# Softmax of three attention tiles: exponential per head on ScalarE, with bias and returned row sums

### Which function is being tuned?

```python
a = jnp.einsum('bnqh,bnkh->bnqk', q, k) * scale      # 16 images, 8 heads, 64 queries x 64 keys
a = a + relative_causal_reshape(pos_scores)
a = a + mask
a = jax.nn.softmax(a, axis=-1)
o = jnp.einsum('bnqk,bnkh->bqnh', a, v)
```

### What does the change do?

For tiles 3, 5 and 7 VectorE no longer subtracts the maximum from the tile: it scales the 8 maxima of each row by -1/8. ScalarE takes the exponential of each group of 64 keys by itself, with the scaled maximum as its bias, and writes the sum of the group's results into `srow`; VectorE's row sum is left out. The other five tiles are as before.

```diff
+BY_ROW = (3, 5, 7)
...
+        def whole(t):
+
+            return sum(n not in BY_ROW for n in range(t + 1))
...
             def exps(t):
-                act.wait_ge(S["shifted"], t + 1)
+                if t in BY_ROW:
+                    act.wait_ge(S["row_bias"], BY_ROW.index(t) + 1)
+                    rows = score[:, t % NS].rearrange("p n b j -> p (n b) j")
+                    for r in range(8):
+                        act.activation(rows[:, r], rows[:, r], ACT.Exp, bias=srow[:, 0, t, r:r + 1], scale=HD ** -0.5,
+                                       accum_out=srow[:, 1, t, r:r + 1]).then_inc(S["row_probs"], 1)
+                    return
+                act.wait_ge(S["shifted"], whole(t))
                 a = score[:, t % NS].rearrange("p n b j -> p (n b j)")
                 act.activation(a, a, ACT.Exp, scale=HD ** -0.5).then_inc(S["probs"], 1)
...
             def shift(t):
                 dve.wait_ge(S["row_max"], t + 1)
+                if t in BY_ROW:
+                    dve.tensor_scalar(srow[:, 0, t], srow[:, 0, t], -HD ** -0.5, None, ALU.mult).then_inc(S["row_bias"], 1)
+                    return
                 dve.tensor_tensor(probs_of(t), probs_of(t), srow[:, 0, t].unsqueeze(2).broadcast_to([P, 8, L]), ALU.subtract)\
                     .then_inc(S["shifted"], 1)
 
             def row_sum(t):
-                dve.wait_ge(S["probs"], t + 1)
+                if t in BY_ROW:
+                    return
+                dve.wait_ge(S["probs"], whole(t))
                 dve.reduce_sum(srow[:, 1, t], probs_of(t), AX.X).then_inc(S["prob_sum"], 1)
 
             def row_recip(t):
-                dve.wait_ge(S["prob_sum"], t + 1)
+                if t in BY_ROW:
+                    dve.wait_ge(S["row_probs"], 8 * (BY_ROW.index(t) + 1))
+                else:
+                    dve.wait_ge(S["prob_sum"], whole(t))
                 dve.reciprocal(srow[:, 2, t], srow[:, 1, t]).then_inc(S["prob_rsum"], 1)
```

More of the change, by code:

```diff
@@ L68, in tower @@
              "qkv_full", "q_ready", "k_ready", "k_ready_dve", "v_ready", "v_ready_act", "emb_full", "emb_ready",
-             "scores_full", "pos_ready", "qk_ready", "rel_added", "row_max", "shifted", "probs", "prob_sum",
+             "scores_full", "pos_ready", "qk_ready", "rel_added", "row_max", "shifted", "row_bias", "row_probs", "probs", "prob_sum",
              "prob_rsum", "normed", "probs_turned", "probs_t", "heads_full", "heads_t", "mixed_full", "h1_ready",
```

### What did one profiled run look like?

One profiled execution on the slowest core, in us unless ns is written; L12 is line 12 of the kernel. 1 busy time (PEld: TensorE's weight loads), 2 busy tenths in 40 slices (PEclk: granted clock), 3 DMA queues, 4 the chain that ended last, 5 costly groups with the idle time before them and its releaser, 6 DMA issues.

```text
span 229.8 us, 4357 instructions
## 1 busy us (share of the span) xinstructions
PE 207.3 (90%) x1538; PEld 158.0 (69%) x1544; DVE 160.6 (70%) x369; ACT 132.7 (58%) x233; POOL 79.2 (34%) x76
## 2 busy tenths in 40 slices
PE   7599899997747999799999999999999887889993
PEld 2247477766646888588888888888888464379973
DVE  4464673298898578978777777787886859794423
ACT  5273466887657587576767676767672233445520
POOL 0014973024256010834444353526242405370000
PEclk9999999999999999999999999999999999799999
DMA  6999404876770000232413323320200000000003
GB/s 173 322 342 282 191 0 91 178 146 136 143 231 0 3 0 3 79 111 62 121 60 127 76 107 74 109 93 0 93 0 0 3 1 0 0 3 0 0 3 91
DMA packets 28066, 19.84 MB, mean 86 GB/s; under 512 B 23696, under 2 KB 25040, under 8 KB 27920
## 3 DMA queue, kind: packets, MB, share of 16 engines
q1 hardware_dynamic: 28048, 19.61, 30.3%
HBM read 15.90 MB, written 3.70 MB: 85 GB/s over the span
## 4 chain that ended last, share of the span: by engine, by line
PE 70%; DVE 15%; DMA 5%; POOL 3%; issue 2%; ACT 2%; SPq 1%; DVEq 0%
PE banks L595 17%; PE banks L597 16%; PE banks L596 16%; DMA x_in<-x_cols 3%; PE banks L947 3%; PE banks L706 3%; PE banks L619 2%; DVE xn L1067 2%; DMA rel_sb<-rel_dram 2%; PE banks L609 2%; PE banks L969 2%; POOL rstd L293 1%; PE banks L757 1%; PE banks L603 1%; PE banks L849 1%
## 5 line engine op out<-in xcount | busy, mean ns | idle before, releaser
L488 ACT ACTIVATE banks<-banks,b 128x512 f32<-128x512 f32 x64 | 40.5, 663 | 18.5 <-PE banks L597 16.1
L1164 DVE TENSOR_TENSOR hid_lo<-banks,hid_hi 128x512 fp32r<-128x512 f32 x64 | 40.9, 681 | 0.0
L1173 DVE CAST hid_hi<-banks 128x512 fp32r<-128x512 f32 x32 | 21.9, 686 | 16.3 <-ACT banks L488 16.3
L320 POOL TENSOR_TENSOR w_lo<-raw,w_hi 128x1024 fp32r<-128x1024 f32 x8 | 19.2, 2401 | 27.2 <-ACT w_hi L499 26.0
L595 PE MATMUL banks<-xt_hi,w_hi 128*128 128x512 f32 x64 | 25.6, 401 | 1.0 <-DVE hid_lo L1164 0.9
L338 POOL TENSOR_TENSOR acc<-acc,scaled 128x512 f32<-128x512 f32 x15 | 19.4, 1296 | 18.3 <-DVE scaled L1219 18.1
L597 PE MATMUL banks<-xt_hi,w_lo 128*128 128x512 f32 x64 | 25.5, 398 | 0.0
L595 PE MATMUL banks<-hid_hi,w_hi 128*128 128x512 f32 x64 | 25.3, 396 | 0.0
L597 PE MATMUL banks<-hid_hi,w_lo 128*128 128x512 f32 x64 | 25.3, 396 | 0.0
L596 PE MATMUL banks<-hid_lo,w_hi 128*128 128x512 f32 x64 | 25.3, 395 | 0.0
L596 PE MATMUL banks<-xt_lo,w_hi 128*128 128x512 f32 x64 | 25.2, 394 | 0.0
(11 more groups left out here) (205 smaller groups left out, 424.2 us busy)
## 6 DMA issues: line engine op xcount, KB each, us to landing
raw<-moe SPq DMA_DIRECT2D x8, 512.0 KB, 4.9
comb_bc<-comb_dram SPq DMA_DIRECT2D x8, 512.0 KB, 4.3
m<-moe SPq DMA_DIRECT2D x1, 2060.0 KB, 8.8
rel_dram<-pos_sb SPq DMA_DIRECT2D x8, 256.0 KB, 3.2
rel_sb<-rel_dram SPq DMA_DIRECT2D x16, 128.0 KB, 3.9
x_in<-x_cols SPq DMA_DIRECT2D x2, 512.0 KB, 6.3
rel_dram<-pads SPq DMA_DIRECT2D x4, 256.0 KB, 6.8
qw<-qkv_w SPq DMA_DIRECT2D x1, 768.0 KB, 9.0
```

The source lines that it names most:

```text
L320: pool.tensor_tensor(w_lo[j][:], raw[j][:], w_hi[j][:].bitcast(F32), ALU.subtract)\
L488: act.activation(bank[ft][:], bank[ft][:], ACT.Silu, bias=b1[j][:, ft:ft + 1]).then_inc(S["silu"], 1)
L1164: dve.tensor_tensor(hid_lo[:, c, ft], bank[ft][:], hid_hi[:, c, ft].bitcast(F32), ALU.subtract)\
L1173: dve.tensor_copy(hid_hi[:, c, 2 * pair + 1], bank[2 * pair + 1][:]).then_inc(S["h_hi"], 1)
```

### What were the times without the change?

| what | value |
|---|---|
| time, median of 3 | 231.3 us (230.67 to 231.85) |
| profiled execution, own time | 231.68 us |
| its span in the trace | 229.8 us |
| PE busy | 207.3 us (90%) |
| DVE busy | 160.6 us (70%) |
| ACT busy | 132.7 us (58%) |
| POOL busy | 79.2 us (34%) |
| PE / DVE / ACT / POOL busy in 64 to 68 us | 2.17 / 3.86 / 2.42 / 2.08 us of 4.00 |

### What was expected?

The prediction took nearly full VectorE, with ScalarE waiting for it, to bound the end of attention, shifting everything after. Earlier pieces but longer ScalarE occupancy made the last copy 0.7 us late: 231.3 + 0.7 = 232.0 us, range 230.4 to 233.8.

### Faster or slower?

The edit hardly moved the run time (+0.46%).

| | before | changed | ratio |
|---|---|---|---|
| median of 11 executions each | 231.3 us (230.29 to 231.87) | 232.35 us (230.99 to 233.04) | 1.0046, 95% interval 1.0024 to 1.0068 |
| profiled execution, own time | 231.68 us | 231.06 us | |
| its span | 229.8 us | 229.2 us | |

The kernel became slower by about 1.05 us, half a per cent. The profiled execution of the changed kernel is among its fastest, and TensorE ran at full clock in it from beginning to end; that of before had one stretch at half clock. The two spans therefore can't be set against each other, but the stages can. One execution of the kernel with pieces for tile 7 only, 234.26 us, was over 1.5% above the fastest of that kernel and is left out of its ratio and count as slow.

What follows compares the result with a forecast made beforehand.

Steps and rivals of the forecast that it cites:

- the 0.7 us forecast for the tail of attention: End of attention, tile 7: last copy of turned probabilities starts at 75.55 instead of 74.88, 0.7 us later, delaying everything after.
- The cost of a piece: ScalarE, exponential of one key group with bias and returned sum: estimated 0.33 us each, 2.6 us a tile.
- ScalarE's queue at tile 7: Pieces start at 69.9 instead of 70.72, hold ScalarE until 72.5 instead of 71.25; last copy behind them starts at 75.55.
- the gain ahead of it: VectorE, three tiles: subtraction and row sum (0.69 us each) replaced by 0.2 us multiplication, some 1.1 us per tile; tile 5 returns half.
- The step that failed: TensorE at tile 7: claimed to wait for the last copy of turned probabilities, so its 0.7 us lateness reaches the total.

### Why the prediction came out right, and where its reasons did not

**The main cause.** The changed kernel is about 1 us slower. What can be accounted for of this is mostly that TensorE's clock falls in attention in more of its executions, and for a smaller part that attention itself is longer. The eight pieces of tile 3 (a piece is the exponential of one group of 64 keys with its returned sum) hold ScalarE for 2.65 us (56.47 to 59.12) where one exponential had held it 0.53. The turned probabilities of tile 2 come behind them, and TensorE sits idle 2.44 us for these instead of 0.22. In the one trace that caught it, the granted clock was at 1.2 GHz from 61 to 64.5 us right behind that idle stretch, and attention took 33.62 us instead of 32.53 and 32.69. Over all runs the mean granted clock was 0.986 or less in 18 of 33 executions of the changed kernel and in 13 of 77 of the kernel before. Eight matmuls of zeros in this one stretch, nothing else altered, brought that to 0 of 12, and the time to 231.54 us beside 231.51 before (ratio 1.0017, interval 0.9988 to 1.0046). The same kind of filler at tile 7 alone left it at 7 of 12, ratio 1.0030.

The Trainium skill, "TensorE: Matmul & The Clock Gate", section "What's actually happening", says that the clock of the array is set by how busy it has lately been, and names two states, 1.2 and 2.4 GHz; the trace agrees, with 0.52 of full clock from 61 to 64 us, behind the idle stretch, and 1.00 ahead of it.

**The size.** Pieces for tiles 3 and 5 alone shortened attention (from the first exponential of its softmax to the first Silu of the mixture) by 0.47 us, pieces for tile 7 alone lengthened it by 0.73; the changed kernel shows 0.15 and 0.31 us in its traces at full clock, all against the one trace of the kernel before. A fall of the clock costs 0.9 to 1.1 us, and comes in 18/33 - 13/77 = 0.38 more of the executions, if each low mean stands for one fall in attention: some 0.4 us on average. Together 0.5 to 0.7 us, at the lower end of the measured 0.55 to 1.57 us (the interval of the ratio times 231.3). What the measured median has beyond that is not accounted for.

**How firm this is.** In the three series of the changed kernel, its executions at 0.986 or less took on average 0.46, 1.44 and 1.26 us longer than its others. The line at 0.986 is a choice: at 0.991 the counts are 18 of 33, 26 of 77 for the kernel before, and 7 of 34 with filler in the stretch at tile 3, the same order with less between. The mean of all granted clocks needs no line: 0.9889, 0.9926 and 0.9934. The time of no single filled kernel is clear of the changed one. Taken together, the three ratios with tile 3's stretch filled, alone or with the others (1.0013, 1.0017, 0.9998) all lie below the four with it open and pieces at all three tiles (1.0046, 1.0035, 1.0037, 1.0030); their means are 0.0028 apart, some 0.65 us. On one and the same chip the count was 6 of 10 without filler and 1 of 10 with all three stretches filled; the 0 of 12 comes from another chip, on which the changed kernel was not run without filler.

**The forecast of 232.0 us, no change by half a per cent.** Measured 232.35, inside the range. That the total came out right is in part luck: of the 0.7 us forecast for the tail of attention the traces at full clock show 0.15 and 0.31, and the clock, which has no term in the sum, brought some 0.4.

**The cost of a piece** was put at 0.33 us without a row that priced the bias with the returned sum. At tile 7 it is 0.33 us from one piece to the next: an exponential of 0.33 and the reading of the sum, of 0.19, overlap. The Trainium skill, "ScalarE: Activation LUTs", section "What ACT_TABLE_LOAD costs", gives 280 ns and 0.833 ns a column for an activation whose bias is read from a tile; 64 columns make 333 ns by that; the trace agrees, with 0.33 us for most pieces of tile 7 and a mean of 346 ns for all 24.

**ScalarE's queue at tile 7** went as forecast, the pieces starting earlier and the copies behind them later: pieces from 69.75 us (said: 69.9), free at 72.42 (72.5), last copy at 75.47 (75.55). So did the gain ahead of it: the scaling takes 0.17 us (said: 0.2), and at tile 5 VectorE gives back 0.33 us in waiting for the sums (said: half of some 1.1).

**The step that failed** is that TensorE waits for this last copy, that of tile 7's turned probabilities, so that all of its lateness is passed on. TensorE stands still for it in neither kernel. Before the change the copy ended at 75.48 us, and TensorE, which was still turning the tokens for the mixture, began with it at 75.89; after it, the copy ended at 76.07 and TensorE went from the same turning straight on to it at 76.12. What TensorE waits for after the change is the copy of tile 6's turned probabilities, further ahead in ScalarE's queue (at 72.94 instead of 72.33): 1.23 us. Before, it began the products of tile 6 at once at 73.12, and then stood 0.16 us for GpSimd's multiplication of tile 7. Part of the lateness falls into that slack; the turning of tile 7 starts 0.23 us later, and everything behind it in TensorE's queue by as much. With pieces for tile 7 alone, where VectorE doesn't come earlier by what it gains at tiles 3 and 5, the same wait of 1.23 us is there and attention is 0.73 us longer. TensorE's timelines, before and changed:

```profile
73.12 0.69 PE L778 MATMUL banks<-probs_t,v_sb 64*64 64x64 f32 x32
73.97 0.66 PE L745 MATMUL banks<-cst,score 128*128 128x128 f32 x4 [0.16 <-POOL score L331]
...
75.36 0.60 PE L603 MATMUL banks<-cst,xn 128*128 128x128 f32 x4
75.89 0.69 PE L778 MATMUL banks<-probs_t,v_sb 64*64 64x64 f32 x32
```

```profile
73.57 0.69 PE L790 MATMUL banks<-probs_t,v_sb 64*64 64x64 f32 x32 [1.23 <-ACT probs_t L473]
74.20 0.66 PE L757 MATMUL banks<-cst,score 128*128 128x128 f32 x4
...
75.58 0.60 PE L615 MATMUL banks<-cst,xn 128*128 128x128 f32 x4
76.12 0.69 PE L790 MATMUL banks<-probs_t,v_sb 64*64 64x64 f32 x32
```

**What was left out.** The sum took TensorE's clock as given. It also looked for the price of the pieces at tiles 5 and 7, where VectorE and the tail stand on the chain, and passed over tile 3. There VectorE's wait (0.84 us) cost nothing in the first trace of the changed kernel, because the positional scores of tile 5 arrive later anyway; in its second trace the pieces of tile 3 were on the chain, through the positional scores of tile 7, which came back at 66.99 us, just ahead of VectorE's addition at 67.08. It was above all TensorE's idle time at tile 3 that mattered.

**What stays open.** The stretch of 2.44 us at tile 3 alone doesn't settle how often the clock falls. With pieces for tile 7 alone the mean clock was low in 5 of 9 executions, though that stretch is not there; its trace shows no fall in attention. With pieces for tiles 3 and 5 alone the stretch is there, and the mean was low in 3 of 10 only. Low means of the kernel before, 13 of 77, were not caught in a trace either.

### What carries over to other kernels?

Moving work from a full engine to one with idle time is priced by that engine's queue: eight small activations with bias and sum cost 2.65 us where one large one cost 0.53, and whatever stands behind them in order waits. Look for what the delayed copies feed, even off the chain: an idle stretch of TensorE that costs nothing by itself (here 2.44 us) can bring its clock down for the work behind it. When a difference of half a per cent doesn't show in one trace, compare the granted clocks of all executions, and fill the suspected stretch with matmuls of zeros to see whether they change.

### What did the runs show of the hardware?

- The row sum that ScalarE returns is a separate instruction behind each activation (mean 198 ns); with it a 128x64 exponential starts every 0.33 us.
- After an idle stretch of 2.44 us, the same in three traces of the changed kernel, the granted clock fell to 1.2 GHz in one of them and stayed at 2.4 in two; it stayed there also in the traces with pieces for tiles 3 and 5 only and with filler at tile 7 only, which have the same stretch (2.45 us). The same program on the same data is not throttled alike from one execution to the next.
- A fall near 197 us, behind an idle stretch in the routing of the second mixture, is in the trace of before (2.06 us idle) and not in the first one of the changed kernel (2.09 us idle); the span of the slower kernel came out 0.6 us shorter on that account. TensorE by windows (length, busy, granted clock, DMA share, GB/s), of before and of the first trace of the changed kernel:

```profile
197.00:198.00 1.00, 1.00 (x3) 0.50 0.00 0
```

```profile
197.00:198.00 1.00, 1.00 (x7) 1.00 0.00 0
```

The same filler matmuls run there: 3 of them in a microsecond at the lower level, 7 at the upper.
